# A decoder layer on eight cores: matmuls moved to pairs over 64 rows on two PSUM banks, with one PSUM pool, on-chip constants and SiLU

### What is the reference?

```python
def attn(x):                       # 16 heads of 16, causal
    q, k, v = per_head(x @ w_qkv)
    s = where(causal, q @ k.T / 16, -1e30)
    return merge(softmax(s) @ v) @ w_o
def xattn(x, ctx):                 # 16 heads of 16, no mask, biases
    q, k, v = x @ Wq.T + bq, ctx @ Wk.T + bk, ctx @ Wv.T + bv
    return merge(softmax(q @ k.T / 4) @ v) @ Wo.T + bo
def ffn(x):                        # integer weights, scale 1/127, hidden 768
    return (silu(x @ wg.T) * (x @ wu.T)) @ wd.T
x = layernorm(x + attn(x))
x = layernorm(x + xattn(x, ctx_1024))
return layernorm(x + ffn(x))       # x, ctx_1024: (16, 256, 256) float32
```

### Which lines change?

- `scores` and `exps` take two heads in one step. Their matmuls alternate between rows 0 to 63 and rows 64 to 127, and the two heads write different banks.
- A matmul over 128 rows becomes two over 64 rows. `pair` runs side 0 over the lower rows beside side 1 over the upper rows, each into its own bank, in a first phase; a second phase swaps the rows and adds the other half. This holds for the projections, the values, the output projections and the feed-forward of the first sequence. Gate and up of the second sequence and all of `down` stay over 128 rows; `weigh` stays as it was but two groups of heads share a bank and are copied out together (`unweigh`).
- `stack` reads only the 64 rows in which its heads lie: 8 matmuls over 64 rows make four head pairs where 4 over 128 rows made two.
- All transposes are made of 64-row halves on two banks.
- The causal mask is added by four matmuls over 64 rows instead of one over 128 for each head.
- The PSUM rings become one pool of 8 banks; the table names the banks of each step. The buffer of exponentials has 10 places instead of 6.
- `select`, the mask and the identities are made by GpSimd instead of being loaded (536 KB less for `select`). The first two weight matrices are loaded and split in halves of 128 KB.
- The gate uses SiLU in place of tanh and a further operation of VectorE; one load of ScalarE's table is placed ahead of it. The order of steps of every engine is new.

```diff
-BANKS = 3
-PROBS = 6
+PROBS = 10
...
-        general = stack.enter_context(nc.psum_tensor("general", [P, BANKS, 512], f32))
-        score = stack.enter_context(nc.psum_tensor("score", [P, 2, 512], f32))
-        logit = stack.enter_context(nc.psum_tensor("logit", [P, 2, 512], f32))
-        summed = stack.enter_context(nc.psum_tensor("summed", [P, 1, SEQ], f32))
+        psum = stack.enter_context(nc.psum_tensor("psum", [P, 8, 512], f32))
...
+            def pair(sides, phase, swapped=None, begins=True, ends=True):
+                swapped = phase == 1 if swapped is None else swapped
+                for i in range(len(sides[0])):
+                    for at in range(2):
+                        rows = slice(at * SLOT, (at + 1) * SLOT)
+                        dst, lhs, rhs = sides[1 - at if swapped else at][i]
+                        last = nc.tensor.matmul(dst, lhs[rows], rhs[rows], start=begins and phase == 0 and i == 0,
+                                                stop=ends and phase == 1 and i == len(sides[0]) - 1)
                 return last
+            def turn_by_halves(blocks_of, width=P):
+                for i, src in enumerate(blocks_of):
+                    for at in range(2):
+                        rows = slice(at * SLOT, (at + 1) * SLOT)
+                        last = nc.tensor.transpose(whole_bank(at)[0:width, i * SLOT:(i + 1) * SLOT], src[rows], ident[rows, rows])
+                return last
...
+                if kind in ("project", "project2"):
+                    took = BANKS["project", what, n]
+                    b = int(what[-1])
+                    tokens = [lambda k, t=t: t[:, b, k, :] for t in turned["ctx" if what[0:2] == "ck" else "x"]]
+                    sides = []
+                    for at in range(2):
+                        name, m = ("s" + "qk"[at], n) if what[0] == "s" else (what[0:2], at)
+                        weight = [lambda k, w=w: w[:, SPLIT.index(name), m * D + k * P:m * D + (k + 1) * P] for w in (w_hi, w_lo)]
+                        sides.append([(psum[:, took[at], 0:SEQ],) + term for term in three(weight, tokens)])
+                    pair(sides, phase=int(kind == "project2")).then_inc(sem["made"], 1)
...
-                    for m in range(2):
-                        t = 2 * n + m
-                        at_high, at_low = (SELECT_AT[name[1], part] + P * (t % 4) for part in ("hi", "lo"))
-                        dst = bank[:, m * SEQ:(m + 1) * SEQ]
-                        nc.tensor.matmul(dst, select[:, at_high:at_high + P], high[:, b, t // 4, :], start=True, stop=False)
-                        last = nc.tensor.matmul(dst, select[:, at_low:at_low + P], low[:, b, t // 4, :], start=False, stop=True)
+                    for m in range(2):
+                        for part in range(2):
+                            for at in range(2):
+                                rows = slice(at * SLOT, (at + 1) * SLOT)
+                                first = SELECT_AT[name[1], ("hi", "lo")[part]] + P * (2 * at + m)
+                                last = nc.tensor.matmul(whole_bank(at)[:, m * SEQ:(m + 1) * SEQ], select[rows, first:first + P],
+                                                        parts[part][rows, b, n, :], start=(part == 0), stop=(part == 1))
...
+                if kind == "scores":
...
+                    if what[0] == "c":
+                        for tile in (first, second):
+                            for at in range(2):
+                                last = nc.tensor.matmul(whole_bank(at)[:, 2 * tile.start:2 * tile.start + SEQ], q_rows[at][:, tile], k_rows[at],
+                                                        start=True, stop=True)
                     else:
...
+                        for at in range(2):
+                            nc.tensor.matmul(whole_bank(at)[:, 0:P], q_rows[at][:, first], k_rows[at][:, first],
+                                             start=True, stop=False, skip_group_check=True)
+                        for at in range(2):
+                            nc.tensor.matmul(whole_bank(at)[:, P:3 * P], q_rows[at][:, second], k_rows[at],
+                                             start=False, stop=False, skip_group_check=True)
+                        for of in range(2):
+                            for at in range(2):
+                                rows = slice(at * SLOT, (at + 1) * SLOT)
+                                width = P - of * SLOT
+                                diagonal = whole_bank(at).rearrange("p (a b c) -> p a b c", a=2, b=2)[:, :, 0, of * SLOT:P]
+                                last = nc.tensor.matmul(diagonal, ident_halves[rows, of, :],
+                                                        causal[rows, 0:width].unsqueeze(1).broadcast_to([SLOT, 2, width]),
+                                                        start=False, stop=(of == 1), skip_group_check=True)
...
+                if kind == "exps":
...
+                    for at in range(2):
+                        last = nc.tensor.matmul(whole_bank(at)[:, 0:SEQ], k_rows[at][:, first], q_rows[at], start=True, stop=True)
+                    for at in range(2):
+                        seen = slice(0, SEQ) if what[0] == "c" else second
+                        last = nc.tensor.matmul(whole_bank(at)[:, SEQ:2 * SEQ - seen.start], k_rows[at][:, second], q_rows[at][:, seen],
                                                 start=True, stop=True)
...
+                    if what == 0:
...
+                        last = pair(sides, phase=int(kind == "chunk2"))
+                    else:
+                        side = sides[int(kind == "chunk2")]
+                        for i, (dst, lhs, rhs) in enumerate(side):
+                            last = nc.tensor.matmul(dst, lhs, rhs, start=(i == 0), stop=(i == len(side) - 1))
...
-                    nc.scalar.activation(tanh[:, n % 2, :], bank[:, 0:SEQ], ACT.Tanh, scale=0.5 * QSCALE).then_inc(sem["high"], 1)
+                    nc.scalar.activation(gated[:, at % 2, :], bank_of(step)[:, 0:SEQ], ACT.Silu, scale=QSCALE).then_inc(sem["gated"], 1)
...
-            pool.dma_start(select[:], selectors).then_inc(arrived["select"], 16)
-            pool.dma_start(ident_bf[:], ident_in).then_inc(arrived["mask"], 16)
-            pool.dma_start(causal[:], mask_in).then_inc(arrived["mask"], 16)
...
+                if step == ("const", "select", 0):
+                    own(nc.gpsimd.memset(select[:].bitcast(f32), 0.0))
+                    spots = select[:, 0:8 * P].rearrange("p (q t s c) -> p q t s c", q=2, t=4, s=2)
+                    where = [[2 * HD, 4], [HD, 2], [1, HD]]
+                    own(put(spots[:, 0, :, :, HD:2 * HD], 1.0, where, 0))
+                    own(put(spots[:, 0, :, :, 2 * HD:3 * HD], 1.0, where, 0))
+                    put(spots[:, 1, :, :, 3 * HD:4 * HD], 1.0, where, 0).then_inc(sem["constants"], 1)
+                if step == ("const", "mask", 0):
...
+                    for rows, t in enumerate((causal, causal_rest)):
+                        own(nc.gpsimd.memset(t[:], 0.0))
+                        keep(t[:], MASKED, [[-1, P]], -rows * SLOT, 1)
```

The start of TensorE's list before, and after (the digits behind @ are the banks):

```diff
-        project.sq0.0 project.sk0.0 stack.sq0.0.2 stack.sk0.0.2.1 scores.s0.0.1 stack.sk0.3 stack.sq0.1 scores.s0.2.3
-        value.sv.0 stack.sq0.3 scores.s0.4.5 project.sk1.0 scores.s0.6.7 project.sq1.0 scores.s0.8.9 maxima.s0.0 stack.sk1.0
+        project.s0.0@01 project.s0.1@23 project2.s0.0.1 stack.sq0.0@45 stack.sk0.0@67 stack.sq0.1@01 stack.sk0.1@23
+        project.s1.0@45 scores.s0.0@67 scores.s0.1@01 scores.s0.2@23 scores.s0.3@67 project2.s1.0 project.s1.1@01
```

More of the change, by code:

```diff
@@ L146, in steps_of @@
 def steps_of(table):
-    out = []
+    out, banks = [], {}
     for word in table.split():
+        word, _, held = word.partition("@")
         kind, what, *numbers = word.split(".")
-        out += [(kind, int(what) if what.isdigit() else what, int(n)) for n in numbers]
-    return out
-ORDERS = {engine: steps_of(table) for engine, table in TABLES.items()}
-RINGS = {"scores": ("score", 2), "exps": ("logit", 2), "weigh": ("summed", 1)}
-def drained_by(step):
+        for n in numbers:
+            step = (kind, int(what) if what.isdigit() else what, int(n))
+            out.append(step)
+            if held:
+                banks[step] = [int(b) for b in held]
@@ L161, in drained_by, with owner @@
+    return out, banks
+ORDERS = {engine: steps_of(table)[0] for engine, table in TABLES.items()}
+BANKS = steps_of(TABLES["pe"])[1]
+def owner(step):
     kind, what, n = step
+    if kind in ("project", "project2"):
+        if what[0] == "s" and what[1] in "qk":
+            return "project", "s" + what[2], n
+        return ("project", what, 0) if what[0] == "c" else ("project", what, n)
     if kind == "stack":
-        return "dve" if what[0:2] == "sk" and n % 2 else "act"
-    return "act" if kind in ("turn", "maxima") or (kind, what) == ("value", "sv") else "dve"
@@ L184, in signals, with place, on, signal @@
```

(156 more changed lines are left out.)

929 lines of the change are left out of this document (523 added, 406 removed).

### Where does the old version spend its time?

How to read it: one execution, slowest core, us unless ns; L and a number is a source line. 1 busy time by engine, 2 the same in 40 slices (tenths; PEclk the granted TensorE clock), 3 DMA queues, 4 the chain that set the end, 5 groups by cost and what they waited for, 6 DMA issues and landing times.

```text
span 158.7 us, 2880 instructions; the slowest of 8 cores (156.6 to 158.7 us)
## 1 busy us (share of the span) xinstructions
PE 144.6 (91%) x1083; PEld 108.4 (68%) x1083; DVE 90.4 (57%) x208; ACT 83.0 (52%) x181; POOL 40.6 (26%) x75
## 2 busy tenths in 40 slices
PE   7466899999999999999999999999999998899970
PEld 2155878877767676667876888666566568779870
DVE  0220274475654446272469887378762737988893
ACT  3313484253544657679661546758588744366200
POOL 7001174030265534266200200000001501413141
PEclk9965599999999999999999999999999999999996
DMA  6799819800000000000000000000000000000002
GB/s 107 183 267 259 292 56 266 323 11 0 0 6 2 0 8 0 2 0 6 0 0 0 4 2 0 2 4 0 2 6 0 0 4 2 0 2 0 4 33 99
DMA packets 4078, 7.75 MB, mean 49 GB/s; under 512 B 800, under 2 KB 2016, under 8 KB 3936
## 3 DMA queue, kind: packets, MB, share of 16 engines
q1 hardware_dynamic: 3344, 4.59, 10.4%
q0 software_dynamic: 720, 2.97, 6.2%
HBM read 7.04 MB, written 0.52 MB: 48 GB/s over the span
## 4 chain that ended last, share of the span: by engine, by line
PE 77%; DVE 8%; DMA 7%; issue 2%; SPq 1%; ACT 1%; POOLq 0%; POOL 0%; DVEq 0%
PE general L407 10%; PE summed L547 8%; PE logit L523 8%; DMA o_un<-x_turned_dram 7%; PE general L466 7%; PE score L484 6%; PE general L583 6%; PE general L467 5%; PE score L495 4%; PE general L571 4%; PE score L489 4%; PE score L491 3%; PE general L556 3%; PE general L562 2%; DVE r L785 1%
## 5 line engine op out<-in xcount | busy, mean ns | idle before, releaser
L649 ACT ACTIVATE probs<-logit 128x384 f32<-128x384 f32 (+1 forms) x64 | 32.9, 546 | 11.7 <-PE logit L528 8.1
L724 DVE TENSOR_REDUCE row_max<-score 128x3 f32<-128x384 f32 x32 | 17.9, 559 | 17.7 <-PE score L495 17.0
L721 DVE TENSOR_REDUCE neg_max<-score 128x2 f32<-128x512 f32 x32 | 21.1, 688 | 8.6 <-PE score L484 8.2
L830 POOL TENSOR_SCALAR_AFFINE_SELECT probs<-probs 128x256 f32<-128x256 f32 x32 | 12.8, 408 | 24.1 <-ACT probs L649 24.1
L821 POOL TENSOR_TENSOR rstd_x<-spread_x,half 128x1 f32<-128x1 f32 x8 | 4.4, 550 | 49.5 <-DVE spread_x L776 49.5
L635 ACT ACTIVATE stack_q<-general 128x512 fp32r<-128x512 f32 x16 | 9.3, 596 | 8.5 <-PE general L467 8.5
L484 PE MATMUL score<-stack_ck,stack_q 64*128 64x256 f32 x64 | 12.5, 325 | 0.2
L466 PE MATMUL general<-projected_q_hi,select 128*128 128x256 f32 x32 | 9.7, 327 | 2.3 <-DVE projected_q_lo L697 2.1
L583 PE MATMUL general<-turned_x_hi,gate_up 128*128 128x256 f32 x48 | 10.9, 308 | 0.6 <-DVE gated L751 0.5
L407 PE MATMUL general<-turned_x_hi,w_hi 128*128 128x256 f32 x24 | 8.0, 334 | 3.4 <-DVE w_lo L686 3.4
L484 PEld LDWEIGHTS score<-stack_ck,stack_q 64*128 64x128 f32 x64 | 7.6, 184 | 4.4 <-DVE neg_max L721 1.7
(11 more groups left out here) (128 smaller groups left out, 353.9 us busy)
## 6 DMA issues: line engine op xcount, KB each, us to landing
gate_up<-gate_up_dram POOLq DMA_DIRECT2D x1, 1536.0 KB, 9.8
probs<-weights_dram SPq DMA_DIRECT2D x3, 256.0 KB, 8.2
down_w<-down_dram POOLq DMA_DIRECT2D x1, 768.0 KB, 11.1
select<-selectors_dram POOLq DMA_DIRECT2D x1, 536.0 KB, 9.8
o_un<-x_turned_dram SPq DMA_DIRECT2D x2, 256.0 KB, 7.3
r<-ctx_turned_dram SPq DMA_DIRECT2D x2, 256.0 KB, 9.5
values_cv<-weights_dram SPq DMA_DIRECT2D x2, 256.0 KB, 9.3
w_whole<-weights_dram SPq DMA_DIRECT2D x2, 256.0 KB, 9.3
```

Of the source, the lines that this page charges most:

```text
L649: nc.scalar.activation(probs[:, probs_slot(step), 0:width], logit[:, slot(step), 0:width], ACT.Exp, scale=CROSS_SCALE if what[0] == "c" el ...
L721: nc.vector.tensor_reduce(neg_max[:, par, :, at], bank.rearrange("p (t k) -> p t k", t=QT), AX, ALU.max, negate=True).then_inc(sem["row_ma ...
L724: nc.vector.tensor_reduce(row_max[:, par, :, at], bank[:, 0:3 * P].rearrange("p (t k) -> p t k", t=3), AX, ALU.max, negate=True).then_inc( ...
```

### What were the times without the change?

| | before |
|---|---|
| time, median of 2 runs | 161.22 us (160.56 to 161.88) |
| profiled execution: time, span of its slowest core | 160.49 us, 158.7 us |
| TensorE matmul busy | 144.6 us (91%), 1083 matmuls |
| TensorE weight load busy | 108.4 us (68%) |
| VectorE busy | 90.4 us (57%), 208 instructions |
| ScalarE busy | 83.0 us (52%), 181 instructions |
| GpSimd busy | 40.6 us (26%), 75 instructions |
| chain that ended last | PE 77%, VectorE 8%, DMA 7% |
| moved from and to HBM | 7.04 MB read, 0.52 MB written |

### What happened to the run time?

Faster: a run takes 22.1% less time than it did.

The changed kernel takes 126.21 us (median of 11 runs, 124.71 to 132.43) beside 162.55 us for the kernel before (10 runs): ratio 0.779, 95% interval [0.773, 0.785]. It is faster by 36 us, and inside the range of the prediction.

What follows compares the result with a forecast made beforehand. TensorE was taken as the bound (132.35 of 135 us busy); 17, 14 and 7.5 us less leave about 94, plus some 10 us of waits a 104 us stretch, span near 128, time 130 us, range 120 to 142.

Steps and rivals of the forecast that it cites:

- Pairs over different halves and banks run together: Matmuls on TensorE over different 64-row halves and different banks overlap as a rule, a pair taking 0.12 us.
- Had the pairs not overlapped: Slower case: halved projections, values and first feed-forward add about 190 slots, 23 us; time about 180 us; chance of slower 0.04.
- Scores and logits give 31 us: TensorE in attention: self 28 us to 10 to 11, 17 less; cross 25 us to 11, 14 less.
- Stacking gives 7.5 us: TensorE's stacking goes from 128 slots of 0.12 us to 64 pairs, 7.5 us less.
- Projections, values, feed-forward give nothing: These keep as many TensorE slots as before, now of pairs, so no time is saved.
- the sum of 38.5 us for TensorE: Savings of 17, 14 and 7.5 us, taking TensorE's work from 132 to about 94 us.
- Some 10 us of waits on VectorE and ScalarE come back: Maxima, exponentials and layer norms bring some 10 us of waits; the stretch was put at 104 us instead of 135.
- VectorE became a bound: At about 94 us TensorE no longer hides VectorE's 83 and ScalarE's 78 us; three engines within 15% of each other.
- A microsecond or so at the start: Smaller first loads save a microsecond or so at the kernel's start.

### Why was the prediction right in the end, and where its sum was wrong?

**Main cause.** TensorE bounded the kernel before (busy for 132.35 of 135 us), and the change took 38 us off its busy time (144.6 to 106.3 us). Experiments split the gain into four steps, each kernel taken at its ratio to the kernel before:

| kernel | ratio | step |
|---|---|---|
| before, 162.5 us | 1 | |
| before, with the 64-row score and logit matmuls made over 128 rows | 0.910 [0.904, 0.917] | -14.6 us |
| changed kernel, all but its transposes over 128 rows | 0.864 [0.856, 0.873] | -7.5 us |
| the same, with scores and logits over 64-row halves again | 0.836 [0.827, 0.845] | -4.5 us |
| changed kernel | 0.779 [0.773, 0.785] | -9.3 us |

(In the second and third of these kernels each score sums two heads, so their values are not the layer's; they serve to measure time.)

The largest step is not the overlap: it is that TensorE lost about 0.12 us whenever the tile form, the rows and columns of the array in use, changed from one matmul to the next, nearly always between 64 and 128 rows. There were 156 such changes before and 26 after. Taking 124 of them out of the kernel before, with no pair and no new order, gave 40% of the gain. Matched one by one with the kernel before, the matmuls away from a change took as long as they had (to 1 us in all), and those at a change took 14.7 us less. Putting 121 changes back into the changed kernel by short 128-row matmuls cost it 7.7 us; there TensorE had idle time that took in 5.6 us more. The Trainium skill says that a change of tiling mode drains TensorE ("TensorEngine Tiling (Array Packing)", Tiling Modes, Key Properties). The trace agrees: two score matmuls between two changes take 0.42 us in the kernel before, and 0.24 us where they have the form of their neighbours.

**"Pairs over different halves and banks run together": right.** Two matmuls over 64 rows start within 0.03 us of each other, and a pair takes 0.12 us. The Trainium skill says that tiles operate independently ("TensorEngine Tiling (Array Packing)", Tiling Modes, Key Properties), and the trace agrees. It goes further than the prediction had it: with the two heads in serial program order the kernel took the same 125.86 us, because the second head's matmuls started beside the first's anyway. But the overlap is worth less time than the prediction gave it. For scores and logits, with everything else but the transposes over 128 rows, it took 11 us off TensorE's time (37.5 to 26.3 us) and 4.5 us off the kernel's, with 17 more changes of form (72 to 89) working against it. The last step, 9.3 us, holds the halved stacking and the pairs of the other matmuls together with 63 changes less (89 to 26). Had the pairs not overlapped, they would have added 224 slots of 0.12 us, not the 190 that the prediction counted.

**"Scores and logits give 31 us" (17 in self attention, 14 in cross attention): mis-sized.** They gave 19 us of TensorE's time (45.9 to 26.6 us). In cross attention the pairs take what was forecast (11.3 us beside 11), but the 25 us before were too much: they were read from the spans of the matmuls (12.5 us busy for the scores), which overlap their neighbours, and from one start to the next these matmuls take 19.3 us. In self attention two heads take 0.9 us and not the 0.6 to 0.7 us that I had put, 14.6 us in all beside 26.1 before; 3.4 us of it are the four mask matmuls over 64 rows in each step, and the changes into and out of the weighted sums were not counted. And 5.3 of the 12.4 us that scores gave needed no overlap: in the kernel before they fell from 27.1 to 21.8 us when they were only made full height.

**"Stacking gives 7.5 us": too small.** It gave 11.6 us (20.6 to 9.0). With the stacking alone put back to 128 rows in the changed kernel, it took 17.8 us, 8.8 more. The rest lies in the kernel before: 1.6 us went when the scores and logits around it were made full height, so that fewer changes of form stood next to it, and its first 13 or so slots took 0.21 us, at a granted clock of 0.52, about 1.3 us that a count of slots at 0.12 us does not show.

**"Projections, values, feed-forward give nothing": wrong in one way.** Their slots cost the same, but as 64-row pairs they spare the changes, and so do the transposes, which the sum left out (11.7 to 7.3 us). With projections, values, output projections and the first feed-forward alone at full height the kernel took 130.11 us, 4 us more, at 79 changes of form in place of 26.

The errors cancelled, which is luck: the sum of 38.5 us for TensorE stands beside 38 us measured, by terms of 31 + 7.5 + 0 (scores and logits, stacking, all else) against 19 + 12 + 7.

**"Some 10 us of waits on VectorE and ScalarE come back": right in size, not shown in cause.** TensorE idled 9.3 us of the stretch from 15 to 119 us, which the prediction had put at 104 us. The longest wait, 3.1 us, is for neither VectorE nor ScalarE but for the transfer of the first maxima, during the bulk loads (272 GB/s from 28 to 32 us). The waits of TensorE after:

```profile
PE psum L650 <- DMA stack_q<-max_t: 3.1, 1, 3.1
PE psum L506 <- DVE w_lo L886: 2.2, 2, 1.1
```

This wait costs more than its 3.1 us. Behind it the granted clock of this core is 0.52, near the 1.2 GHz level, and a score step of two heads takes 0.84 us of TensorE (33.22 to 34.06 us) in place of 0.39 (15.22 to 15.61 us). The busy us of PE, PEld, DVE, ACT, POOL, then granted clock and DMA:

```profile
32.00:36.00 4.00, 3.23 (x36) 2.56 (x40) 1.02 (x2) 0.87 (x2) 0.79 (x2) 0.52 0.03 10
```

It also tells the cores apart. In the profiled execution cores 1, 3, 5 and 7 waited 2.6 to 3.2 us here, had a granted clock of 0.52 to 0.80 from 32 to 36 us, and took 122.6 to 124.2 us; cores 0, 2, 4 and 6 waited 0.6 to 2.1 us, kept a clock of 1.00, and took 118.0 to 119.6 us. The metric is the slowest core, so some of these 5 us may be left to gain; no run tests it.

That VectorE became a bound did not hold: with 8 us less of VectorE's maxima the changed kernel gained 1 to 1.5 us, and the kernel before gained about 3 us, though its TensorE seemed never idle.

**"A microsecond or so at the start": too small.** The first score matmul starts at 15.22 us instead of 20.41. Stacking starts at 12.55 us instead of 16.50: TensorE still waits twice for split weights, for 2.2 us in all instead of 3.4, and its wait for the first split projection is 0.19 us instead of 2.15. In the kernel before the first stacking steps also ran at the lower clock (slots of 0.21 us until 19.6 us, a granted clock of 0.52 in 10 to 20 us, which is the 1.2 GHz level); after, the slots are 0.12 us from 11.7 us on, at 0.92 in those 10 us. The start gave 5.2 us in place of one, and that is the 4 us by which the time ended under the 130 us forecast.

### What carries over to other kernels?

On a saturated TensorE count how often neighbouring matmuls change between row heights, not only their slots: at about 0.12 us a change, mixing 64-row and 128-row work in one interleaved list cost this kernel 14.6 us, more than the overlap of its heads gave later (4.5 us). Give all work one form, even at twice the matmuls (grouping the steps of one form should spare changes too, but no run tests it); in this kernel pairs over two halves and two banks cost the same slot of 0.12 us as one full-height matmul. Price a group of matmuls by the distance of their starts and not by their spans. When a sum comes out right, compare its terms with the trace before believing them.

### What did the hardware show that was not expected?

- Matmuls over different 64-row halves need not stand side by side in the program: in serial order both heads' first matmuls started 0.05 us apart, ahead of the second matmul of the first head, at no cost (125.86 us beside 126.21).
- Most of what a change of form costs falls on the matmul ahead of it, whose slot grows from 0.12 to 0.21 us, so the loss looks like a slow matmul of the step before.
- Two consecutive matmuls over the same 64 rows, each with its own weights, also follow at 0.12 us when no change of form is between (kernel before, timeline of TensorE):

```profile
98.57 0.28 PE L523 MATMUL logit<-stack_q,stack_ck 64*128 64x256 f32 x1
98.69 0.28 PE L525 MATMUL logit<-stack_q,stack_ck 64*128 64x256 f32 x1
```
